# The weighted results of a mixture of experts: parked and summed at the end, or added onto the output by the scatter

## The diff under test

`chosen_y` is gone. The table in DRAM that named a row for each place of a slot holds a pair now: the token and its weight; free places name one of 128 rows added behind the output, with weight 0. ScalarE takes a slot's result out of PSUM with that weight as its scale, into one of two halves of `ry`. `res` is stored to the output in four pieces, while and after the second shared expert is added. Each scatter adds onto the output in DRAM, and waits until the scatter before it has landed, the first until `res` is stored. The loads, weighing, adds and stores at the end are taken out. The 128 added rows are zeroed near the start.

```diff
-        chosen_y = nc.dram_tensor("chosen_y", (TOPK * TILES * P + SLOTS * P, DM), F32).ap()
+        slot_tag = nc.dram_tensor("slot_tag", (SLOTS * P, 2), F32).ap()
-        ry = rb("ry", [P, DM])
+        ry = rb("ry", [P, 2, DM])
...
+            sp_.wait_ge(zero_ready, 1)
+            sp_.dma_start(out_d[TILES * P:(TILES + 1) * P, :], zero[:]).then_inc(dump_zeroed, 16)
...
-            sp_.dma_start(rows_f[:], slot_row.rearrange("(p s) o -> p (s o)", p=P)).then_inc(ring_loaded, 16)
+            sp_.dma_start(tags[:], slot_tag.rearrange("(p s) o -> p s o", p=P)).then_inc(ring_loaded, 16)
...
             load_whole(6)
+            store = lambda q: sp_.dma_start(res_dram(out_d)[:, q * CH:(q + 1) * CH, :], res[:, q * CH:(q + 1) * CH, :]).then_inc(res_stored, 16)
+            for q in range(CH - 1):
+                sp_.wait_ge(added, TILES + (q + 1) * CH)
+                store(q)
             sp_.wait_ge(down_step, NSH * CH * IT)
             load_whole(7)
+            sp_.wait_ge(added, NSH * TILES)
+            store(CH - 1)
...
             sp_.wait_ge(ry_saved, 16 * SLOTS)
-            for g in range(GROUPS):
-                for k in range(TOPK):
-                    sp_.dma_start(picked[:, k, ts_, :], rows_[:, k, ts_, :]).then_inc(picked_loaded[g], 16)
-            for g in range(GROUPS):
-                sp_.dma_start(res_dram(out_d)[:, ts_, :], res[:, ts_, :]).then_inc(stored, 16)
-            sp_.wait_ge(stored, 16 * GROUPS)
...
             def send(n):
+                if n:
+                    pool.wait_ge(ry_saved, 16 * n)
+                else:
+                    pool.wait_ge(res_stored, 16 * CH)
+                    pool.wait_ge(dump_zeroed, 16)
                 pool.wait_ge(ry_ready, n + 1)
-                pool.indirect_dma_start(chosen_y, bass.IndirectOffsetOnAxis(ap=slot_rows[:, n:n + 1], axis=0), ry[:], None).then_inc(ry_saved, 16)
+                pool.indirect_dma_start(out_d, bass.IndirectOffsetOnAxis(ap=slot_rows[:, n:n + 1], axis=0), ry[:, n % 2, :], None,
+                                        bounds_check=(TILES + 1) * P - 1, compute_op=ALU.add).then_inc(ry_saved, 16)
...
-            def result(n):
+            def result(n, side):
                 act.wait_ge(ry_ps, n + 1)
-                act.wait_ge(ry_saved, 16 * n)
-                act.activation(ry[:], bank[6][:, 0:DM], ACT.Copy).then_inc(ry_ready, 1)
+                if not isinstance(n, int) or n > 1:
+                    act.wait_ge(ry_saved, 16 * (n - 1))
+                act.activation(ry[:, side, :], bank[6][:, 0:DM], ACT.Identity, scale=tags[:, tile(n), 1]).then_inc(ry_ready, 1)
...
-                    dve.scalar_tensor_tensor(res[:, t, :], picked[:, k, t, :], slot_w[:, k, t:t + 1], res[:, t, :],
-                                             ALU.mult, ALU.add).then_inc(added, 1)
```

More of the change, by code:

```diff
@@ L73, in program @@
         split_d = nc.dram_tensor("split_d", (NE, P, 2, WEXP), F32).ap()
-        slot_row = nc.dram_tensor("slot_row", (SLOTS * P, 1), F32).ap()
-        chosen_y = nc.dram_tensor("chosen_y", (TOPK * TILES * P + SLOTS * P, DM), F32).ap()
+        slot_tag = nc.dram_tensor("slot_tag", (SLOTS * P, 2), F32).ap()
         mamba = ExitStack()
@@ L86, in program @@
         w_out_s = mb("w_out_s", [P, XT, DM])
-        mb("spare", [P, DM])
+        zero = mb("zero", [P, DM])
         later = mb("later", [P, P])
@@ L157, in program @@
         ffn.close()
-        combine = ExitStack()
-        picked = combine.enter_context(nc.sbuf_tensor("picked", [P, TOPK, TILES, DM], F32))
-        combine.close()
         routed = ExitStack()
@@ L180, in program @@
         slot = rb("slot", [P, 2, TOPK, TILES])
-        slot_w = rb("slot_w", [P, TOPK, TILES])
         slot_i = rb("slot_i", [P, TOPK, TILES], mybir.dt.uint32)
@@ L190, in program @@
         slot_t = rb("slot_t", [P, TOPK, TILES], mybir.dt.uint32)
[L191 to L194, removed]
+        tag = rb("tag", [P, TOPK, TILES, 2])
+        tags = rb("tags", [P, SLOTS, 2])
         slot_rows = rb("slot_rows", [P, SLOTS], mybir.dt.int32)
@@ L253, in program @@
             sem(n) for n in ("xst_ps", "xsh_ready", "xsl_ready", "rg_ps", "rg_ready", "rh_ready", "rht_ps", "rhh_ready", "rhl_ready", "ry_ps", "ry_ready", "ry_saved"))
+        zero_ready = sem("zero_ready")
         xs_loaded = [sem(f"xs_loaded{i}") for i in range(2)]
@@ L257, in program @@
         part_saved = [[sem(f"part_saved{w}_{i}") for i in range(4)] for w in range(2)]
-        GROUPS = 8
-        POOL_ADDS = 3
-        weighed, pool_added = sem("weighed"), sem("pool_added")
+        dump_zeroed, res_stored = sem("dump_zeroed"), sem("res_stored")
         counts_used, rows_filled, rows_sent, rows_ready, row_step = (
             sem(n) for n in ("counts_used", "rows_filled", "rows_sent", "rows_ready", "row_step"))
-        picked_loaded = [sem(f"picked_loaded{i}") for i in range(GROUPS)]
         stage_loaded = [sem(f"stage_loaded{i}") for i in range(NSH)]
-        wh_ready, wl_ready, gate_ps, up_ps, gate_ready, prod_ready, hh_ready, hl_ready, down_step, added, stored = (
-            sem(n) for n in ("wh_ready", "wl_ready", "gate_ps", "up_ps", "gate_ready", "prod_ready", "hh_ready", "hl_ready", "down_step", "added", "stored"))
+        wh_ready, wl_ready, gate_ps, up_ps, gate_ready, prod_ready, hh_ready, hl_ready, down_step, added = (
+            sem(n) for n in ("wh_ready", "wl_ready", "gate_ps", "up_ps", "gate_ready", "prod_ready", "hh_ready", "hl_ready", "down_step", "added"))
         def tile(t):
@@ L302, in ahead @@
             return (b + 1, 0) if more and c + 1 == CH else None
-        res_dram = lambda d: d.rearrange("(t p) d -> p t d", p=P)
+        res_dram = lambda d: d[0:TILES * P, :].rearrange("(t p) d -> p t d", p=P)
         block = ctx.enter_context(nc.Block())
@@ L316, in _ @@
             sp_.dma_start(res[:, CH:, :], res_dram(u_in)[:, CH:, :]).then_inc(u_loaded, 16)
+            sp_.wait_ge(zero_ready, 1)
+            sp_.dma_start(out_d[TILES * P:(TILES + 1) * P, :], zero[:]).then_inc(dump_zeroed, 16)
             sp_.wait_ge(win_split, 4)
             sp_.wait_ge(wout_split, 2)
+            sp_.wait_ge(dump_zeroed, 16)
             sp_.dma_start(stage[0][:], experts_d[NE]).then_inc(stage_loaded[0], 16)
@@ L346, in _ @@
             load_whole(0)
-            sp_.wait_ge(numbers_ready, 5)
-            sp_.dma_start(slot_row.rearrange("(p s) o -> p (s o)", p=P), no_row[:]).then_inc(rows_filled, 16)
+            sp_.wait_ge(numbers_ready, 6)
+            sp_.dma_start(slot_tag.rearrange("(p s) o -> p s o", p=P), tags[:]).then_inc(rows_filled, 16)
             sp_.wait_ge(wl_ready, NSH * PIECES)
@@ L382, in _ @@
             sp_.wait_ge(ry_saved, 16 * SLOTS)
-            for g in range(GROUPS):
-                ts_ = slice(g * TILES // GROUPS, (g + 1) * TILES // GROUPS)
-                rows_ = chosen_y[0:TOPK * TILES * P, :].rearrange("(k t p) d -> p k t d", k=TOPK, p=P)
-                for k in range(TOPK):
-                    sp_.dma_start(picked[:, k, ts_, :], rows_[:, k, ts_, :]).then_inc(picked_loaded[g], 16)
-            for g in range(GROUPS):
[L389 to L393, removed]
-                sp_.dma_start(res_dram(out_d)[:, ts_, :], res[:, ts_, :]).then_inc(stored, 16)
-            sp_.wait_ge(stored, 16 * GROUPS)
         @block.gpsimd
@@ L402, in _ @@
             pool.memset(before[:], 1.0).then_inc(const_built, 1)
+            pool.memset(zero[:], 0.0).then_inc(zero_ready, 1)
             pool.memset(eps[:], EPS).then_inc(const_built, 1)
@@ L488, in _ @@
             pool.iota(tile_no[:], [[1, SLOTS]], channel_multiplier=0, allow_small_or_imprecise_dtypes=True).then_inc(numbers_ready, 1)
-            pool.iota(row_of[:], [[TILES * P, TOPK], [P, TILES]], channel_multiplier=1, allow_small_or_imprecise_dtypes=True).then_inc(numbers_ready, 1)
-            pool.iota(no_row[:], [[1, SLOTS]], base=TOPK * TILES * P, channel_multiplier=SLOTS, allow_small_or_imprecise_dtypes=True).then_inc(numbers_ready, 1)
+            pool.iota(tag[:, :, :, 0], [[0, TOPK], [P, TILES]], channel_multiplier=1, allow_small_or_imprecise_dtypes=True).then_inc(numbers_ready, 1)
+            pool.iota(tags[:, :, 0], [[0, SLOTS]], base=TILES * P, channel_multiplier=1, allow_small_or_imprecise_dtypes=True).then_inc(numbers_ready, 1)
+            pool.memset(tags[:, :, 1], 0.0).then_inc(numbers_ready, 1)
             pool.wait_ge(slots_ready, 1)
@@ L496, in _ @@
                 for k in range(TOPK):
-                    pool.indirect_dma_start(slot_row, bass.IndirectOffsetOnAxis(ap=slot_i[:, k, t:t + 1], axis=0), row_of[:, k, t:t + 1], None).then_inc(rows_sent, 16)
+                    pool.indirect_dma_start(slot_tag, bass.IndirectOffsetOnAxis(ap=slot_i[:, k, t:t + 1], axis=0), tag[:, k, t, :], None).then_inc(rows_sent, 16)
             def fetch(n):
@@ L520, in _ @@
                 send(n)
[L522 to L529, removed]
         @block.scalar
@@ L776, in _, with routed_tile @@
             turned(0)
```

(21 more changed lines are left out.)

## The program it belongs to

```python
topk_w, topk_i = jax.lax.top_k(sigmoid(x @ w_router.T), 2)     # 8 experts, 2 per token
topk_w = topk_w / sum(topk_w)
comb[t, topk_i] += topk_w
expert_out[t, e] = (silu(x @ wg[e].T) * (x @ wu[e].T)) @ wd[e].T
out[t] = x1[t] + sum_e comb[t, e] * expert_out[t, e] + sum_j shared_j(x[t])    # 2 shared experts
```

## The kernel as it stood

| | |
|---|---|
| time, median of 3 executions | 726.69 us (726.49 to 727.76) |
| the profiled execution's own time | 727.48 us |
| its span | 725.7 us |
| PE busy | 638.9 us, 88% of the span |
| DVE, ACT, POOL busy | 433.9, 328.7, 211.2 us |
| last slot's result in `ry` | 696.55 us after the start |
| loads of `chosen_y`, sum and stores | from there to the end |
| HBM read, written | 48.72 MB, 25.07 MB |

### Profiler output for the unedited kernel

One profiled execution on the slowest core, in us unless ns is written; L12 is line 12 of the kernel. 1 busy time (PEld: TensorE's weight loads), 2 busy tenths in 40 slices (PEclk: granted clock), 3 DMA queues, 4 the chain that ended last, 5 costly groups with the idle time before them and its releaser, 6 DMA issues.

```text
span 725.7 us, 12948 instructions
## 1 busy us (share of the span) xinstructions
PE 638.9 (88%) x3844; PEld 551.9 (76%) x3845; DVE 433.9 (60%) x871; ACT 328.7 (45%) x696; POOL 211.2 (29%) x251
## 2 busy tenths in 40 slices
PE   3969989988989869999979999999999999999920
PEld 2647868877877758788858888799898989899920
DVE  6757888887877648777637764543433433344425
ACT  3655674673693242245445452533443334334411
POOL 2024154245236310057600100332332333233213
PEclk9989999999999859999999999999999999999975
DMA  6200000000000032003989702215225163411146
GB/s 221 109 1 1 8 15 9 9 9 14 7 7 15 16 123 110 1 2 114 403 335 404 280 0 68 85 43 197 100 65 238 43 254 117 186 43 43 30 139 222
DMA packets 23230, 74.17 MB, mean 102 GB/s; under 512 B 4320, under 2 KB 14560, under 8 KB 21280
## 3 DMA queue, kind: packets, MB, share of 16 engines
q1 hardware_dynamic: 18432, 63.55, 23.2%
q0 software_dynamic: 4768, 10.25, 4.5%
HBM read 48.72 MB, written 25.07 MB: 102 GB/s over the span
## 4 chain that ended last, share of the span: by engine, by line
PE 65%; DVE 12%; DMA 10%; ACT 7%; issue 4%; DVEq 0%; SPq 0%; ACTq 0%; POOL 0%
PE bank L1319 16%; PE bank L1321 15%; PE bank L1320 15%; DMA chosen_y<-ry,slot_rows 5%; PE bank L1437 3%; PE bank L1643 2%; DMA whole<-experts_dram 2%; PE bank L1428 2%; DVE gate L1054 2%; DMA split_d<-ring 2%; DVE hl L1056 2%; PE bank L1420 2%; ACT hh L707 2%; PE bank L1412 2%; DVE res L1312 1%
## 5 line engine op out<-in xcount | busy, mean ns | idle before, releaser
L503 POOL DMA_INDIRECT pair<-xn_d,slot_token x39 | 37.8, 969 | 180.5 <-PE bank L1617 130.4
L1319 PE MATMUL bank<-ring,xsh 128*128 x234 | 87.2, 372 | 2.4 <-DVE xsl L1253 1.8
L1321 PE MATMUL bank<-ring,xsl 128*128 x234 | 83.6, 357 | 0.0
L1320 PE MATMUL bank<-ring,xsh 128*128 x234 | 83.5, 357 | 0.0
L1267 DVE TENSOR_TENSOR rh<-rg,bank 128x256 f32<-128x256 f32 (+1 forms) x117 | 43.3, 375 | 56.4 <-ACT rg L754 56.2
L754 ACT ACTIVATE rg<-bank 128x256 f32<-128x256 f32 (+1 forms) x117 | 40.0, 352 | 78.3 <-PE bank L1321 78.3
L1257 DVE TENSOR_TENSOR rhl<-bank,rhh 128x512 fp32r<-128x512 f32 x39 | 26.9, 691 | 70.5 <-ACT rhh L759 70.5
L1319 PE MATMUL bank<-x2h,ring 128*128 (+1 forms) x160 | 64.3, 402 | 1.9 <-DVE ring L1194 1.7
L1320 PE MATMUL bank<-x2l,ring 128*128 (+1 forms) x160 | 63.6, 398 | 0.0
L1321 PE MATMUL bank<-x2h,ring 128*128 (+1 forms) x160 | 63.6, 398 | 0.0
L508 POOL DMA_INDIRECT chosen_y<-ry,slot_rows x39 | 39.8, 1021 | 79.5 <-ACT ry L769 79.5
(11 more groups left out here) (253 smaller groups left out, 1727.1 us busy)
## 6 DMA issues: line engine op xcount, KB each, us to landing
whole<-experts_dram SPq DMA_DIRECT2D x9, 1920.0 KB, 8.4
split_d<-ring SPq DMA_DIRECT2D x16, 960.0 KB, 11.7
ring<-split_d SPq DMA_DIRECT2D x4, 3840.0 KB, 12.6
picked<-chosen_y SPq DMA_DIRECT2D x16, 256.0 KB, 5.3
xn_d<-xn SPq DMA_DIRECT2D x16, 128.0 KB, 1.7
out_dram<-res SPq DMA_DIRECT2D x8, 256.0 KB, 3.8
ahead_of<-experts_dram SPq DMA_DIRECT2D x1, 1920.0 KB, 7.5
res<-u_dram SPq DMA_DIRECT2D x1, 1536.0 KB, 9.2
```

The source lines that it names most:

```text
L503: pool.indirect_dma_start(xs[:, n % 2, :], None, xn2_d, bass.IndirectOffsetOnAxis(ap=slot_token[:, n:n + 1], axis=0)).then_inc(xs_loaded[n ...
L1319: pe.matmul(out, ah, bh, start=start, stop=False)
L1320: pe.matmul(out, ah, bl, start=False, stop=False)
L1321: return pe.matmul(out, al, bh, start=False, stop=stop)
```

## Timing with the edit

Faster: a run takes 3.9% less time than it did.

| | before | after |
|---|---|---|
| time, median | 727.23 us (726.49 to 730.66, 4 executions) | 700.03 us (698.41 to 701.63, 4 executions) |
| ratio, 95% interval | | 0.9613 (0.9582 to 0.9645) |
| span of the profiled execution | 725.7 us | 696.7 us |
| start to the first slot's result (its copy out of PSUM starts) | 460.2 us | 457.3 us |
| first to last slot's result | 235.9 us | 228.3 us |

The kernel is 27 us faster by the medians; the two profiled executions are 29.0 us apart. The last three lines of the table split those 29.0 us: 2.9 before the first slot's result, 7.6 within the 39 slots, 18.5 to 18.6 behind them (the two ways of counting differ by the 0.1 us that the weighed copy is longer). The profiled execution of the changed kernel was the fastest of its four (698.41 us), so the two are further apart than the medians.

A forecast was written before the change was run, and what follows sets the result against it. TensorE was taken to bound the routed slots at 6.09 us each; removing the end phase gave 702.2 us, adding scatters about 704, the median's 1.0 us above the span about 704.7; predicted 704.5 us, range 701.5 to 712.

The forecast's parts named there:

- end phase: Behind the last slot: everything from the last scatter's landing at 699.2 us to the end goes, except about 3 us.
- the sum: Whole span: near 702.2 us with a plain scatter, 1 to 2 us more for the adding one, about 704.
- The term for what is left behind the last landing: End of the span: about 3 us remain behind the last store's landing, with 3.8 us taken for that store.
- The adding scatter's price: Scatter onto the output: it must also read the output, estimated 1 to 2 us above the plain scatter's 2.4 us.
- what is added elsewhere should mostly hide: Routed slots and before: chained scatters and `res` stores mostly hide; slots of 6.09 us against a plain scatter's 2.4 us.
- a cushion: Slots beside weight loads: slower scatters may delay single slots a microsecond or two, though `ry`'s second half absorbs most.
- The feared case: Routed slots: adding scatters take 8 us, 39 in a row set the pace, about 779 us; slower had chance 0.11.

## Looking back

### Why the prediction was right in direction and missed its range

Forecast were 704.5 us and a range from 701.5 to 712; measured were 700.03. The kernel gained 27.2 us in the medians where 22 were forecast.

**The main cause: the end phase is gone.** Behind the last slot's result the kernel before spent 29.2 us on scatter, loads of the parked rows, sums and stores; the changed one spends 10.6. These 18.6 us of the 29.0 between the two profiled executions are what the prediction was built on. Three kernels with the whole sum at the end needed 29.1 to 29.3 us there, three without it 10.4 to 11.1, with one half of `ry` or two, adding or plain.

**Where the sum missed.** It had the span of the changed kernel end near 704 us; it ended at 696.7. The 39 slots gave 7.6 us where nothing was forecast, 2.9 came before the first slot, and behind the last result 3.1 of the forecast 21.7 us weren't saved. The median was put 1.0 us above the span and lay 3.3 above it, as the profiled execution was the fastest of four.

**The term for what is left behind the last landing was too small.** It was taken as 3 us, from the kernel before, by giving its last store the median 3.8 us of all eight; that store landed in 2.1, at 721.0 us, and 4.7 us were left. The changed kernel has 5.9. What ends the span in both is GpSimd's drain, the instruction that ends the block on its queue. It took 9.5 to 10.3 us in all seven profiled executions, and begins when GpSimd's last instruction is handed over. With GpSimd's adds left out of the kernel before, the drain ran from 697.7 to 707.9 us under the sums, and the span ended 0.4 us behind the last landing instead of 4.7. With a plain scatter in the changed kernel the last landing came at 688.2 us, and the end at 696.1 all the same. In the changed kernel GpSimd's last instruction is the last scatter, so all of the drain lies behind the last result.

**The adding scatter's price was right, and didn't matter.** Forecast were 1 to 2 us above the plain one's 2.4; it took 3.8. Replacing it by a plain scatter gave 699.54 us against 700.03, within the spread of the runs. The Trainium skill, "DMA: Bandwidth & Descriptors", in its rules for kernel authors, says that an accumulating DMA reads its destination and writes it later with nothing held in between, and tells to wait for the earlier DMA's semaphore. The change does so by sending each scatter behind the landing of the one before. No run here sent them otherwise; the trace shows that the waiting fits, as 3.8 us of landing, with 1.6 of GpSimd's within it, stand against slots of 6.0.

**The step that failed outright: "what is added elsewhere should mostly hide".** The slots were taken as neutral at best, and the profile's line on ScalarE's waits for a scatter (13.6 us in four places from 560 to 690 us, the longest 4.5; 26.4 us in eight places over the whole run) was read as a risk for the new, slower scatter. It was a cost that the old kernel paid. Its single `ry` could be filled only when the scatter before had landed, which beside each of the four 3840 KB weight loads took 8.2 to 8.5 us, against a slot of 6.1; TensorE then waited too, and lost 1.0 to 1.6 us per load. The second half of `ry` takes that away: put into the kernel before, with the loop over two slots and the scatters' waits that come with it, it brought the 39 results from 235.9 to 230.3 us and the time to 0.9935 (0.9904 to 0.9965), and no gap at a load was left. In the changed kernel the results take 228.3 us. So the slots gained 7.6 us where about nothing was forecast, 4 to 5 of them by the second half. About 3 more are a quiet pace of 6.01 instead of 6.10 us a slot. Half of it came with a shift of tiles by 156 bytes, in a single execution; the rest came with ScalarE's loop over two slots and the remaining edits, which no run took apart, and the mechanism of both is open.

**The second half was counted as a cushion and was a condition.** With `ry` cut to one half the changed kernel took 729.92 us, 1.0046 of before (1.0010 to 1.0082): the adding scatter takes 11.4 to 11.9 us beside a load, ScalarE waited up to 9.0 us for it, TensorE stood still 5.5 us, and the 39 results took 258.4 us. Part of that loss is the clock: during such a stop TensorE's granted clock fell to 0.50 (1.2 of 2.4 GHz), and the down product after the stop took 3.4 us instead of 1.8. The Trainium skill, "TensorE: Matmul & The Clock Gate", Part 1, says that the throttled clock is the default and that activity releases it. The trace agrees: the granted clock was 1.00 until TensorE stood still, 0.50 from 508.7 us, within the stop, to 515.5 us, and 1.00 again behind that, when TensorE had had work since 510.8 us. The feared case, adding scatters so slow that they set the pace of all slots (779 us), asked for 8 us each; they take that long only beside the loads.

**Probably not of the change: 2.9 us.** The profiled execution of the changed kernel reached its first slot 2.9 us sooner than that of the kernel before, though the Mamba stage is the same code. A version of the kernel before with nothing but later tiles shifted by 156 bytes did so too. Both had a mean granted clock of 0.83 between 240 and 280 us, the kernel before 0.70. All four profiled kernels with the shifted tiles had 0.83 and all three without had 0.70, so the layout isn't ruled out; but the clock differs from one execution of a kernel to the next as well, and with it the time (0.973 and 698.4 us, 0.966 and 701.6 us in the changed kernel). Where a difference between two single executions is split up, this part has to be kept aside; the medians are 27.2 us apart, not 29.0.

### What to carry to other kernels

When results are written from a buffer, look up how long the slowest of these DMAs took beside the big loads, not the median: at 8.5 us against a slot of 6.1 the single buffer cost 4 to 5 us here, and at 11.5 us, with the adding scatter, 30. An addition that the last DMA can do itself takes the whole phase of reload, sum and store off the end (18.6 us), and here it was the buffer's second half that kept the slower DMA from taking it back. The span of these kernels ended with GpSimd's drain and not with the last byte, unless GpSimd had stopped early: the drain took about 10 us from GpSimd's last instruction, so where something else can end the kernel, GpSimd should be done 10 us earlier.

### What the runs showed of the hardware

- GpSimd's drain at the end of the block took 9.53 to 10.28 us in all seven kernels: 9.83 where its last instruction was an add (three), 9.53 behind an adding scatter (two), 10.26 and 10.28 behind a plain one, though that one landed about 1.2 us sooner. It ended 9.1 us behind the end of GpSimd's last instruction, 7.8 where that was an adding scatter. ScalarE's and VectorE's took 0.5 to 0.9 us.
- VectorE's adds of 128 x 256 values took up to 831 ns while GpSimd added beside them, and 483 to 485 ns without it.
- With adding scatters the software queue had 8512 packets, with plain ones 4768. An adding scatter keeps GpSimd 1.58 us, a plain one 0.98 to 1.03, and lands in 3.8 us, a plain one in 2.4 to 2.5. Beside a 3840 KB load it lands in 10.9 to 11.9 us, a plain one in 8.2 to 9.2.
- The same code between 240 and 280 us had a mean granted clock of 0.70 in three profiled executions and 0.83 in four, and the three reached the routed slots at 460.1 to 461.7 us, the four at 456.6 to 457.3.
